# Two normalisations run batch by batch behind the products ahead of them, and three loads and builds at another place

### What is the reference?

```python
def _layernorm(x, axis=-1, eps=1e-05):
    m = jnp.mean(x, axis=axis, keepdims=True)
    v = jnp.var(x, axis=axis, keepdims=True)
    return (x - m) / jnp.sqrt(v + eps)
...
# L2_ffn (D = 512, F = 1376)
up = xt @ W_up.T
gate = jax.nn.silu(xt @ W_gate.T)
y = gate * up @ W_down.T
...
# L3_xattn (32 query heads, 8 key heads, head size 128); keys and values come from ctx_4096
q = q * cos + _rotate_half(q) * sin
k = k * cos + _rotate_half(k) * sin
scores = jnp.einsum('bhqd,bhkd->bhqk', q, k) / jnp.sqrt(jnp.float32(D))
scores = jnp.where(mask == 0, jnp.float32(-1000000000.0), scores)
attn = jax.nn.softmax(scores, axis=-1)
x = jnp.einsum('bhqk,bhkd->bhqd', attn, v)
return x.transpose(0, 2, 1, 3).reshape(nb, q_len, H * D) @ Wo
...
# L3_ffn (16 groups of 32 columns, each to 128 and back), columns permuted before and after
t = x.reshape(b * l, Dm)[:, perm].reshape(b * l, h, d)
t = jnp.einsum('bhd,hdm->bhm', t, up)
t = jax.nn.gelu(t, approximate=False)
t = jnp.einsum('bhm,hmd->bhd', t, down).reshape(b * l, h * d)[:, unperm]
...
x = x + _L2_ffn_ref(_layernorm(x, axis=-1), ...)
x = x + _L3_xattn_ref(_layernorm(x, axis=-1), ctx_4096, ctx_4096, ...)
x = x + _L3_ffn_ref(_layernorm(x, axis=-1), L3_ffn_up, L3_ffn_down, L3_ffn_perm)
```

### What does the change do?

The fourth normalisation starts in the last group of down products: after each batch's add DVE takes its statistics and root at once, the normalised row one batch later, and PE transposes batches 0 to 4 behind the products of batches 3 to 7. One of the four products of the context that stood between the transposes goes behind the fourth query product. The mask and the first keys are loaded once the last hidden tile is split, ahead of the last add; the mask and the raw keys take storage that is free by then. The last normalisation is threaded in the same way through the last steps of the attention; pick, put and the down blocks are built in steps 60 to 63 (the zeroing by POOL in steps 8 to 11) in storage that the attention no longer uses. gel, gel_h and gel_l of the last network get four buffers in place of three, two and two. The main part of the diff, with little of the context:

```diff
@@ -366,10 +362,15 @@
-        gel = probs
+        pick = [ring_h[:, place_of(U_L3X + 56 + k), :] for k in range(KT)]
...
+        down_h, down_l = [cTh[:, 2 * i:2 * i + 2, :].rearrange("p a (t c) -> p (a t) c", c=P) for i in range(2)]
+        put = cTl[:, 0:2, :].rearrange("p a (k c) -> p (a k) c", c=512)
+        gel = [stage[:, (U_L3F + 2 + i) % STAGE, :] for i in range(4)]
+        gel_h = [ring_h[:, place_of(U_L3X + 60 + i), :] for i in range(4)]
+        gel_l = [ring_l[:, place_of(U_L3X + 60 + i), :] for i in range(4)]
@@ -973,11 +971,9 @@
                 store_kv(i)
-            load.upto(U_L3X)
-
-            sp.wait_ge(x_done, XD_L3X)
+            load.upto(U_L3X + 4)
+            sp.wait_ge(g_hl, 2 * len(FT))
             nc.sync.dma_start(mask3[:, :, :], d["mask3"].rearrange("b i j -> i b j")).then_inc(s_rest, 16)
-            load.upto(U_L3X + 4)
@@ -997,6 +993,8 @@
                 keys_load(0, half)
+            sp.wait_ge(x_done, XD_L3X)
+            for half in range(2):
                 values_load(0, half)
@@ -1142,8 +1139,9 @@
-            lo.upto(U_L3X)
-            ln_pool(g, LN_L3X[0])
+            lo.upto(U_L3X + 3)
+            for b in range(B):
+                ln_root(g, LN_L3X[0], b)
@@ -1470,14 +1474,19 @@
-            hi.upto(U_L3X)
-            for q in range(4):
-                kv_act(a, 29 + q)
-                ln_act(a, LN_L3X[1], xTh_b, 2 * q + 2, 2 * q)
+            hi.upto(U_L3X + 3)
+            ln_act(a, LN_L3X[1], xTh_b, 6)
+            kv_act(a, 29)
+            ln_act(a, LN_L3X[1], xTh_b, 7, 6)
             hi.upto(U_L3X + 4)
+            kv_act(a, 30)
+            ln_act(a, LN_L3X[1], xTh_b, 8, 7)
+            kv_act(a, N_KV)
             hi.upto(U_L3X + 8)
...
                 h, b = n // B, n % B
+                if n >= 63:
+                    ln_act(a, LN_L3F[1], xTh_b, n - 62, n - 63)
                 if n:
@@ -1522,9 +1534,9 @@
                 a.wait_ge(z_up, n // 4 + 1)
-                if n >= 3:
-                    a.wait_ge(z_gl, n - 2)
-                nc.scalar.activation(gel[:, n % 3, :], bank[n % 4][:], ACT.Gelu).then_inc(z_g, 1)
+                if n >= 4:
+                    a.wait_ge(z_gl, n - 3)
+                nc.scalar.activation(gel[n % 4], bank[n % 4][:], ACT.Gelu).then_inc(z_g, 1)
                 if n % 4 == 0 and 1 <= n // 4 < 6:
@@ -1788,20 +1800,23 @@
                 low2(2 * group[-1] + 1, group)
-                for b in range(B):
-                    v.wait_ge(g_y, B * i + b + 1)
-                    if i:
-                        v.wait_ge(x_done, XD_L2F + B * i)
-                    nc.vector.tensor_tensor(X[:, b, :], X[:, b, :], bank[4 + b % 2][:], ALU.add).then_inc(x_done, 1)
-                    if i == len(FGROUPS) - 1:
-                        ln_step(v, LN_L3X[0], b)
-            ln_step(v, LN_L3X[0], B)
-            ln_step(v, LN_L3X[0], B + 1)
+                last = i == len(FGROUPS) - 1
+                for b in range(B + 3 if last else B):
+                    if b < B:
+                        v.wait_ge(g_y, B * i + b + 1)
+                        if i:
+                            v.wait_ge(x_done, XD_L2F + B * i)
+                        nc.vector.tensor_tensor(X[:, b, :], X[:, b, :], bank[4 + b % 2][:], ALU.add).then_inc(x_done, 1)
+                        if last:
+                            ln_one(v, LN_L3X[0], b)
+                    if last and 1 <= b <= B:
+                        ln_row(v, *LN_L3X, b - 1)
+                    if last and b >= 3:
+                        ln_low(v, LN_L3X[1], b - 3, xTh_b, xTl_b)
...
             link(v, v_chain, nc.vector.tensor_scalar(mask3[:, :, :], mask3[:, :, :], 0.0, None, ALU.is_equal))
-            ln_dve(v, *LN_L3X, xTh_b, xTl_b)
             v.wait_ge(ln_t, B * (LN_L3X[1] + 1))
@@ -1837,16 +1852,20 @@
                 rope_queries(p)
-            for n in range(67):
+            for n in range(71):
                 h, b = n // B, n % B
-                if n >= 3:
+                if 3 <= n < 67:
                     m = n - 3
...
                     if m >= 56:
-                        ln_step(v, LN_L3F[0], m - 56)
+                        ln_one(v, LN_L3F[0], m - 56)
+                if n >= 64 and n < 68:
+                    ln_row(v, *LN_L3F, n - 60)
+                if n >= 63:
+                    ln_low(v, LN_L3F[1], n - 63, xTh_b, xTl_b)
                 if n < 64:
@@ -1869,15 +1888,29 @@
                     rope_keys(h + 1, 0)
-            ln_step(v, LN_L3F[0], B)
-            ln_step(v, LN_L3F[0], B + 1)
-
-            ln_dve(v, *LN_L3F, xTh_b, xTl_b)
-
-            v.wait_ge(s_rest, 144)
-            link(v, v_chain, nc.vector.tensor_copy(perm_f[:, 0:516], perm_i[:, 0:516]))
-            for k in range(KT):
-                nc.vector.tensor_scalar(pick[:, k, :], perm_f[:, 0:512], col(C_IOTA + k), None, ALU.is_equal).then_inc(z_pick, 1)
+                if n == 60:
+                    v.wait_ge(a3_ad, rope_q(63))
+                if 60 <= n < 64:
+                    ln_row(v, *LN_L3F, n - 60)
+                if n == 62:
+                    v.wait_ge(s_rest, 144)
+                    link(v, v_chain, nc.vector.tensor_copy(perm_f, perm_i.bitcast(I32)))
+                    link(v, v_chain, nc.vector.tensor_copy(perm_c[:, 4:8], perm_c[:, 0:4].bitcast(I32)))
+                    for k in range(KT):
+                        nc.vector.tensor_scalar(pick[k], perm_f, col(C_IOTA + k), None, ALU.is_equal).then_inc(z_pick, 1)
+                if n == 61:
+                    v.wait_ge(z_dn, 4)
+                    v.wait_ge(w_lo, U_L3F + 2)
+                    for to, fro in ((down_h, slot(U_L3F + 1)[0]), (down_l, slot(U_L3F + 1)[1])):
+                        for gr in range(4):
+                            dst = to.rearrange("p (t g) c -> p t g c", g=4)[:, :, gr, 32 * gr:32 * gr + 32]
+                            ins = nc.vector.tensor_copy(dst, f32(fro).rearrange("p (t g c) -> p t g c", t=4, g=4)[:, :, gr, :])
+                    ins.then_inc(z_dn, 1)
+                if n == 63:
+                    for k in range(KT):
+                        ins = nc.vector.tensor_scalar(put[:, k, :], iota[:, :], perm_c[:, 4 + k:5 + k], None, ALU.is_equal)
+                    ins.then_inc(z_pick, 1)
+
             def tile_lo(n):
@@ -2298,6 +2320,8 @@
                     ins.then_inc(g_y, 1)
+                    if last and b >= 3:
+                        ln_turn(t, LN_L3X[1], b - 3)
                 u += len(group)
@@ -2313,11 +2337,17 @@
+            ln_turn(t, LN_L3X[1], 5)
             kv_pe(t, 29)
-            ln_pe(t, LN_L3X[1], lambda b: kv_pe(t, 30 + b // 2) if b in (1, 3, 5) else None)
+            ln_turn(t, LN_L3X[1], 6)
+            kv_pe(t, 30)
+            ln_turn(t, LN_L3X[1], 7)
+            kv_pe(t, 31)
             t.wait_ge(ln_lo, B * (LN_L3X[1] + 1))
-            for p in range(5):
+            for p in range(4):
                 queries3(p)
+            kv_pe(t, N_KV)
+            queries3(4)
             t.wait_ge(c_ev, N_KV)
@@ -2364,18 +2394,20 @@
                         owed[0] += 3
-
-            ln_pe(t, LN_L3F[1])
-            t.wait_ge(ln_lo, B * (LN_L3F[1] + 1))
+                if n >= 62:
+                    ln_turn(t, LN_L3F[1], n - 62)
+
             def permuted(n):
...
                     t.wait_ge(z_tl, n - 1)
+                else:
+                    t.wait_ge(ln_lo, B * LN_L3F[1] + 4 * n + 4)
                 c = slice(n % 2 * HALF, (n % 2 + 1) * HALF)
...
                         t.wait_ge(z_pick, k + 1)
-                    w = pick[:, k, n // 2 * P:(n // 2 + 1) * P]
+                    w = pick[k][:, n // 2 * P:(n // 2 + 1) * P]
                     nc.tensor.matmul(bank[4 + n % 2][:], w, xTh_b[:, k, c], start=k == 0, stop=False)
@@ -2399,16 +2431,19 @@
                 if m == 0:
-                    t.wait_ge(z_dn, 1)
+                    t.wait_ge(z_dn, 5)
                 if m % 4 == 0 and o >= 2:
...
                 dst = bank[6 + o % 2][:]
-                nc.tensor.matmul(dst, down_h[:, hh, :], gel_h[:, m % 2, :], start=m % 4 == 0, stop=False)
-                nc.tensor.matmul(dst, down_l[:, hh, :], gel_h[:, m % 2, :], start=False, stop=False)
-                nc.tensor.matmul(dst, down_h[:, hh, :], gel_l[:, m % 2, :], start=False, stop=m % 4 == 3).then_inc(z_dp, 1)
-
-            permuted(0)
+                nc.tensor.matmul(dst, down_h[:, hh, :], gel_h[m % 4], start=m % 4 == 0, stop=False)
+                nc.tensor.matmul(dst, down_l[:, hh, :], gel_h[m % 4], start=False, stop=False)
+                nc.tensor.matmul(dst, down_h[:, hh, :], gel_l[m % 4], start=False, stop=m % 4 == 3).then_inc(z_dp, 1)
+
+            for b in range(4, B):
+                ln_turn(t, LN_L3F[1], b)
+                if b == 5:
+                    permuted(0)
             permuted(1)
...
             permuted(2)
```

(44 more changed lines are left out.)

### What did one profiled run look like?

The page is one execution under the profiler, slowest core; times in us unless marked ns, Lnnn a source line. Parts: engine busy times, 40 slices in busy tenths (PEclk is TensorE's granted clock), DMA queues, the critical chain, the costliest instruction groups (busy, mean ns, idle before and its releaser), DMA issues.

```text
span 1501.6 us, 20656 instructions
## 1 busy us (share of the span) xinstructions
PE 1337.1 (89%) x6958; PEld 1008.8 (67%) x6958; DVE 963.3 (64%) x2110; ACT 596.3 (40%) x1609; POOL 540.7 (36%) x544
## 2 busy tenths in 40 slices
PE   2878878888898999999999879999999999998587
PEld 1545544666677776687877757777787777776354
DVE  6999945578433688732222577777777777776644
ACT  2787763262222445342212224434344443433241
POOL 5001014532231434142211264455454544543163
PEclk9999978998997999999999989999999999999699
DMA  5111102312021000031110221111111111100001
GB/s 163 57 38 35 29 15 70 96 59 95 32 77 49 1 15 22 1 106 42 47 38 15 97 72 36 50 36 55 59 57 50 36 50 64 57 22 1 7 1 57
DMA packets 53609, 71.68 MB, mean 48 GB/s; under 512 B 5935, under 2 KB 24688, under 8 KB 53506
## 3 DMA queue, kind: packets, MB, share of 16 engines
q1 hardware_dynamic: 52592, 69.15, 14.7%
q10 hardware_dynamic: 914, 1.22, 0.3%
HBM read 55.67 MB, written 10.49 MB: 44 GB/s over the span
## 4 chain that ended last, share of the span: by engine, by line
PE 65%; DVE 19%; issue 6%; POOL 5%; ACT 3%; DMA 2%; SPq 1%; POOLq 0%; DVEq 0%; ACTq 0%
PE bank L410 15%; PE bank L415 14%; PE bank L414 14%; PE bank L2352 3%; DVE topv L1576 3%; PE bank L2330 2%; PE bank L2243 2%; DVE top L1570 2%; PE bank L2225 2%; DVE xn L1833 1%; PE bank L2339 1%; PE bank L497 1%; DVE bank L1855 1%; DVE nbias L1603 1%; DVE xn L1819 1%
## 5 line engine op out<-in xcount | busy, mean ns | idle before, releaser
L1032 POOL TENSOR_TENSOR ring_l<-stage,ring_h 128x512 fp32r<-128x512 f32 x137 | 183.9, 1362 | 240.2 <-ACT ring_h L1202 240.2
L410 PE MATMUL bank<-xTh_b,ring_h 128*128 128x512 f32 x464 | 191.4, 412 | 8.5 <-issue 4.3
L414 PE MATMUL bank<-xTl_b,ring_h 128*128 128x512 f32 x464 | 185.4, 400 | 0.0
L415 PE MATMUL bank<-xTh_b,ring_l 128*128 128x512 f32 x464 | 185.1, 399 | 0.0
L1153 POOL TENSOR_TENSOR q<-xn 128x512 f32<-128x512 f32 x64 | 82.2, 1284 | 214.0 <-DVE xn L1833 214.0
L410 PE MATMUL bank<-ring_h,o3h 128*128 128x512 f32 x256 | 125.6, 491 | 0.8 <-issue 0.8
L1486 ACT ACTIVATE probsT<-bank 128x512 f32<-128x512 f32 x64 | 38.3, 599 | 205.5 <-PE bank L2339 205.5
L1495 ACT ACTIVATE probs<-bank,nbias 128x128 f32<-128x128 f32 x256 | 90.7, 367 | 64.4 <-DVE nbias L1857 64.4
L410 PEld LDWEIGHTS bank<-xTh_b,ring_h 128*128 128x128 f32 x464 | 88.8, 191 | 29.4 <-issue 10.3
L415 PEld LDWEIGHTS bank<-xTh_b,ring_l 128*128 128x128 f32 x464 | 88.4, 191 | 21.7
L414 PEld LDWEIGHTS bank<-xTl_b,ring_h 128*128 128x128 f32 x464 | 88.8, 191 | 18.4
(11 more groups left out here) (331 smaller groups left out, 3273.2 us busy)
## 6 DMA issues: line engine op xcount, KB each, us to landing
stage<-in_units_dram SPq DMA_DIRECT2D x137, 256.0 KB, 3.0
ring_l<-k SPq DMA_DIRECT2D x64, 64.0 KB, 2.0
raw_k<-kvs SPq DMA_DIRECT2D x16, 256.0 KB, 2.0
kraw<-raw_k SPq DMA_DIRECT2D x16, 256.0 KB, 3.4
v<-raw_v SPq DMA_DIRECT2D x16, 256.0 KB, 2.9
raw_v<-kvs SPq DMA_DIRECT2D x12, 256.0 KB, 2.0
stage<-in_context_dram SPq DMA_DIRECT2D x8, 256.0 KB, 2.9
out_dram<-X SPq DMA_DIRECT2D x8, 256.0 KB, 2.0
```

What stands on the lines that cost most here:

```text
L410: ins = nc.tensor.matmul(out_ap, wh, mh, start=start, stop=False)
L414: nc.tensor.matmul(out_ap, wh, ml, start=False, stop=False)
L415: return nc.tensor.matmul(out_ap, wl, mh, start=False, stop=stop)
L1032: nc.gpsimd.tensor_tensor(ring_l[:, place_of(u), :], stage[:, u % STAGE, :], f32(ring_h[:, place_of(u), :]), ALU.subtract).then_inc(w_lo, 1)
```

### What were the times without the change?

| | |
|---|---|
| time, median of 3 runs (lowest to highest) | 1507.87 us (1502.34 to 1507.92) |
| profiled execution: time / span | 1503.44 us / 1501.6 us |
| granted TensorE clock, mean over the span | 0.952 of full |
| PE busy | 1337.1 us (89%) |
| DVE busy | 963.3 us (64%) |
| ACT busy | 596.3 us (40%) |
| POOL busy | 540.7 us (36%) |
| chain that ended last, by engine | PE 65%, DVE 19%, issue 6%, POOL 5%, ACT 3%, DMA 2% |

### What happened to the run time?

Change in run time: -1.6%.

The changed kernel takes 1481.76 us (median of 4 runs, 1477.75 to 1483.91), the kernel before beside it 1505.99 us; the ratio is 0.9839 with a 95% interval of 0.9808 to 0.9870, so some 24 us or 1.6% less. The prediction of 1475 us with a range of 1464 to 1488 held it, but 9 of the 33 us that it counted on did not come.

A forecast was written before the change was run, and what follows sets the result against it. The prediction took chains of waits, not TensorE's busy share, to bound both joints. First joint 8 us, second 19 and last stage 6 sum to 33 us: 1507.9 less 33 is 1475 us, range 1464 to 1488.

The forecast's parts named there:

- waits and not TensorE's busy share bound the joints: At both joints TensorE idles or does filler work while batches are normalised, so the chain of waits bounds them.
- The first joint: Between third network and fourth attention: queries 12 us earlier, less 2.8 and about 1 given back, 8 us gained.
- the five transposes ahead of the network's last add: First joint: five batches already transposed by the last add, at about 2.2 us more in front of it.
- the key rotations: First joint, on VectorE ahead of the third query product: they stay and move with mask and keys.
- 12 were forecast for the queries: First joint: the query products of the fourth attention start 12 us earlier.
- The context product put behind the queries and the late output weights: First joint: the moved product gives back 2.8 us, the output weights, whose load waits for its store, about 1 more.
- less 1 for transposes in the last steps: Last steps of the attention: the added transposes cost 1 us, taking the second joint's gain from 20 to 19 us.
- The forecast's adverse case: Late output weights hold the attention's first steps and added work stretches its last ones: about 1517 us; slower given 0.02.
- The rest of the second joint: From the attention's last add to the first down product: 20 us gained, before 1 us is taken off for transposes.
- the last batch's chain: Second joint, last add to first permuting product, 15.0 us before: one batch's chain of about 6 us stays.
- 8.5 were allowed: Second joint, first permuting to first down product, 19.5 us before: permuting and up products, gelu and splits stay, about 8.5 us.
- The last stage: Down products' waits for low parts, 12.3 us after the first long one: four buffers save half, 6 us.

### Why was the prediction right, and where its sum was not?

The main cause of the measured outcome, 24.2 us less (1505.99 to 1481.76): work that had stood on the chain of waits between two stages, with TensorE waiting, went behind products of the stage ahead, and the buffers of the last network became deeper. Put back one at a time, the last normalisation with its builds costs 9.1 us (1490.87 against 1481.76), the fourth normalisation with mask and keys 8.4 us (1491.00 against 1482.56 on the same chip), and the old buffers of the last network 5.4 us (1487.16 against 1481.76). The three sum to 22.9 of the 24.2 us. The first and the third of these compare different chips; the traces, which compare the stretch concerned alone, give 10.1, 9.0 and 6.6 us.

**The forecast that waits and not TensorE's busy share bound the joints: right.** From the last add of the attention to the first permuting product it was 14.95 us and is 3.49, from there to the first down product 19.46 and 14.15 us, while both profiles have the same 6958 matmuls. The granted clock of these two stretches rose from 0.59 and 0.68 to 1.00 and 0.92: with the waits some matmuls at 0.43 us instead of 0.23 went too.

**The first joint, between third network and fourth attention, was forecast at 8 us and gave 9.0 in the traces and 8.4 in the run that undid it, but by misses that cancel.** The forecast let the five transposes ahead of the network's last add cost 2.2 us; the stretch from the last hidden tile to that add grew by 6.5 us (18.1 to 24.6). GpSimd split seven weight units, 8.8 us, ahead of the first root, so the first transpose came late and held the down products that stand behind it in TensorE's order. With three splits ahead of the roots and then one after each, the stretch was 21.0 us, which is 2.9 over the kernel before and close to the forecast. On the other side the forecast moved the key rotations unchanged; they took 9.1 us on VectorE before (1.66 + 3.39 + 1.68 + 2.36) and take 5.2 after (0.69 + 1.39 + 0.69 + 2.38), as GpSimd's splits no longer run beside them. Reckoned from the last hidden tile, the third query product came 10.4 us earlier (51.9 to 41.5 us) where 12 were forecast for the queries. The context product put behind the queries and the late output weights were to give back 3.8 us; the stretch up to the first add of the attention grew by 1.5 us only, with its granted clock at 0.91 and not 0.82. That the sum of this joint came out close is luck in part.

**The term that was mis-sized: "less 1 for transposes in the last steps".** The last steps of the attention cost 6.6 us more (33.0 to 39.6 from the seventh-last add to the last), not 1. The forecast priced the transposes and put the builds in these steps at nothing in its sum. What stretched the steps was VectorE's order: the permutation matrices and down blocks (1.1 to 2.3 us a step) stood between one step's low part and the next step's mask and minimum, so that ScalarE's exponentials, GpSimd's scaling and TensorE's transposes all waited for them. VectorE was busy for 28.4 of these 39.6 us, 72%, and yet set the pace, for its idle time lay elsewhere, 1.58 us behind each row minimum, until the exponentials come. With the same builds moved into that gap the last seven adds stood 34.5 us apart, 1.5 over the kernel before and close to the forecast's 1, and the kernel took 1475.6 us against 1482.6 on the same chip. This is the largest part of the missing 9 us. The forecast's adverse case, last steps stretched by the work put into them, was thus real in kind and far from large enough.

**The rest of the second joint, between fourth attention and last network: 16.8 us for the 20 forecast.** 6 us were allowed for the last batch's chain. 3.5 of them stand ahead of the first permuting product; half of the permuting products need only the first four batches and run meanwhile, and the chain holds the others for another 2.4 us. Up to the first down product 14.15 us remain, with those 2.4, where 8.5 were allowed. ScalarE takes three permuted tiles before the first gelu and then loads the function table (1.28 us), so the first gelu begins 4.0 us after the last of its up products was issued (1397.33 to 1401.33). The trace of the kernel before already had 11.0 us from the first permuting product to the first gelu (1404.89 to 1415.93) and the same order on ScalarE. That this order costs those 4.0 us is read from the trace; no run changed it.

**The last stage: 6 us forecast, 5.5 measured.** TensorE's waits for low parts behind the first long one fell from 12.3 to 3.1 us, and went back to 12.3 with the old buffers. The forecast took half of the 12.3 us, since GpSimd's time for each tile stays. The size came out, for another reason: 9.2 us of these waits went, and 3.3 us came back as five waits of the up products for gelu.

What stays open: the medians of single edits differ by somewhat more than the stretches that they change (with the splits in turn the stretch is 3.6 us shorter, while the ratio of 0.9803 against 0.9848 makes some 7 us). The part of the program ahead of every edit took from 821.8 to 828.8 us in the nine profiles, so differences of this size can come from there. From the last hidden tile of the third network to the kernel's last add, which leaves that part out, single profiles took 675.3 us before, 651.0 and 653.8 after, 645.6 with the builds in the gap and 647.8 with the splits in turn; with the first joint, the buffers or the second joint put back they took 660.9, 657.4 and 660.7. Mask, transposes and rotations of the first joint were only put back together, so what each of them pays alone is not shown.

### What carries over to other kernels?

When a normalisation is threaded batch by batch into the stage ahead, every engine that it passes through needs a look at what stands ahead of it in that engine's order: here a queue of weight splits on GpSimd cost 3.6 us and builds on VectorE 5.1 us, both with idle time a few instructions further on. Fill the gap that a loop's own wait leaves (here VectorE's 1.58 us behind the minimum until the exponentials), not the seam between two steps. And price a stage's busy share by where its idle time lies, for an engine that is 72% busy can set the pace.

### What did the runs show of the hardware?

The key rotation reads two operands from SBUF. It took 0.69 us for 128 x 512 elements with GpSimd idle and 1.66 to 1.68 us while GpSimd split weights (128 x 512, two SBUF inputs), again 1.67 us with the first joint put back; the rotation of queries, whose one input is in PSUM, took 0.69 us in all of them. The Trainium skill's page "SBUF — State Buffer", section "Who interferes with whom", says that a VectorE instruction with two SBUF inputs contends with a GpSimd instruction that reads SBUF, and that one with at most one SBUF input outside the two-port modes does not. The traces agree with that rule, both ways. GpSimd pays too: its four splits beside the rotations took 6.38 us, 1.6 us each, against 1.26 us each (8.81 us for seven) where no rotation ran.

TensorE's granted clock fell behind the idle stretch among the last down products: it was 1.00 of full ahead of a 2.4 us wait (829.0 to 831.5 us), 0.56 over the nine products behind it (834.8 to 838.5), which took mostly 0.43 us each, and 1.00 again from 839.1 us on, at 0.23 us each. At the joints of the kernel before it was 0.50 from 849.5 to 853.4 us, behind a wait of 3.5 us and two batches' transposes, and from 1405.0 to 1409.5 us, behind transposes with waits between them; 0.50 of full is the lower of its two levels, 1.2 GHz. With the wait among the down products gone, in the run with three splits ahead and one after each root, the clock of that stretch was 1.00.
